# Coordinates and their embedding matrix moved to partitions 32 to 39 in a fused vision layer

**Profile.** How to read it: one execution, slowest core, us unless ns; L and a number is a source line. 1 busy time by engine, 2 the same in 40 slices (tenths; PEclk the granted TensorE clock), 3 DMA queues, 4 the chain that set the end, 5 groups by cost and what they waited for, 6 DMA issues and landing times.

```text
span 360.9 us, 7182 instructions
## 1 busy us (share of the span) xinstructions
PE 330.2 (91%) x1862; PEld 276.4 (77%) x1862; DVE 237.1 (66%) x472; ACT 207.9 (58%) x488; POOL 265.1 (73%) x296
## 2 busy tenths in 40 slices
PE   3999888888888759999999999999999999999994
PEld 2543345666656448889999999999999999999992
DVE  0122769767865897766677667766766676677665
ACT  1115873866765444656666656765666566656662
POOL 2000328998763445799999999999999999999992
PEclk9999999999999858999999999999999999999997
DMA  8930000010000004896464665674656746646202
GB/s 300 382 92 0 2 0 0 2 46 0 2 0 2 0 12 135 201 232 158 140 184 121 151 173 124 162 166 133 171 139 143 182 118 171 161 121 166 68 0 89
DMA packets 15580, 40.11 MB, mean 111 GB/s; under 512 B 2128, under 2 KB 11344, under 8 KB 15568
## 3 DMA queue, kind: packets, MB, share of 16 engines
q1 hardware_dynamic: 15568, 39.97, 41.6%
HBM read 38.76 MB, written 1.20 MB: 111 GB/s over the span
## 4 chain that ended last, share of the span: by engine, by line
POOL 28%; PE 22%; issue 18%; DVE 13%; ACT 9%; SPq 3%; DMA 2%; POOLq 2%; ACTq 1%; DVEq 1%
POOL hid L1043 23%; PE bank L343 5%; DVE prod L902 5%; POOL wl L1001 4%; ACT act_g L720 4%; SPq L313 2%; PE bank L406 2%; PE bank L415 2%; PE bank L437 2%; ACT wh L628 2%; DMA pat<-patches 1%; PE bank L426 1%; PE bank L460 1%; PE bank L366 1%; PE bank L372 1%
## 5 line engine op out<-in xcount | busy, mean ns | idle before, releaser
L1043 POOL TENSOR_TENSOR hid<-prod,pat 128x392 f32<-128x392 f32 x128 | 145.8, 1158 | 14.3 <-DVE prod L902 13.0
L908 DVE TENSOR_TENSOR hidl<-hid,hidh 128x392 fp32r<-128x392 f32 x132 | 92.6, 702 | 63.9 <-ACT hidh L726 63.9
L726 ACT ACTIVATE hidh<-hid 128x392 fp32r<-128x392 f32 x132 | 69.6, 527 | 69.2 <-POOL hid L1043 69.1
L519 PE MATMUL bank<-x2h,wh 128*128 128x392 f32 x264 | 94.0, 356 | 0.7 <-ACT logits L704 0.5
L521 PE MATMUL bank<-x2h,wl 128*128 128x392 f32 x264 | 91.1, 345 | 0.0
L520 PE MATMUL bank<-x2l,wh 128*128 128x392 f32 x264 | 90.8, 344 | 0.0
L902 DVE TENSOR_TENSOR prod<-bank,act_g 128x392 f32<-128x392 f32 x132 | 73.5, 557 | 2.6 <-ACT act_g L720 2.4
L720 ACT ACTIVATE act_g<-bank 128x392 f32<-128x392 f32 x132 | 64.6, 489 | 14.9 <-PE bank L521 12.6
L519 PEld LDWEIGHTS bank<-x2h,wh 128*128 128x128 f32 x264 | 50.3, 191 | 5.3 <-issue 0.9
L520 PEld LDWEIGHTS bank<-x2l,wh 128*128 128x128 f32 x264 | 50.5, 191 | 0.0
L521 PEld LDWEIGHTS bank<-x2h,wl 128*128 128x128 f32 x264 | 50.3, 190 | 0.0
(11 more groups left out here) (125 smaller groups left out, 408.9 us busy)
## 6 DMA issues: line engine op xcount, KB each, us to landing
pat<-gate_scratch SPq DMA_DIRECT2D x60, 392.0 KB, 5.2
wraw<-experts SPq DMA_DIRECT2D x33, 192.0 KB, 2.4
pat<-patches SPq DMA_DIRECT2D x3, 1176.0 KB, 12.5
pat<-gate_scratch SPq DMA_DIRECT2D x16, 98.0 KB, 2.8
pat<-patches SPq DMA_DIRECT2D x2, 588.0 KB, 4.8
out<-xman SPq DMA_DIRECT2D x4, 196.0 KB, 2.1
wts<-weights SPq DMA_DIRECT2D x1, 691.0 KB, 6.6
cst<-consts SPq DMA_DIRECT2D x1, 520.5 KB, 7.4
```

The costliest lines, as they stand in the source:

```text
L519: pe.matmul(b[:, 0:CW], wh[:, hs, a:a + P], x2h[:, c, :], start=True, stop=False)
L726: act.activation(hidh[:, c, :], hid[:, c % 2, :], ACT.Copy).then_inc(hidh_ready, 1)
L908: dve.tensor_tensor(hidl[:, c, :], hid[:, c % 2, :], hidh[:, c, :].bitcast(F32), ALU.subtract).then_inc(hidl_ready, 1)
L1043: pool.tensor_tensor(hid[:, c % 2, :], prod[:, c % 2, :], gate, ALU.mult).then_inc(hid_ready, 1)
```

**Timings so far.**

| what | value |
|---|---|
| median of 3 runs | 361.72 us (361.3 to 362.65) |
| the profiled execution's own time | 362.77 us |
| its span in the profile | 360.9 us |
| mean granted TensorE clock | 0.975 of full speed |
| busy: TensorE | 330.2 us (91%) |
| busy: TensorE weight loads | 276.4 us (77%) |
| busy: VectorE | 237.1 us (66%) |
| busy: ScalarE | 207.9 us (58%) |
| busy: GpSimd | 265.1 us (73%) |

**Computes.**

```python
x = patches @ W_patch + b_patch + pos_embed
coords = x @ W_coord + b_coord                 # 8 features
spinor = x @ W_spinor + b_spinor               # 4 features
K0 = jnp.sum(spinor * spinor, axis=-1)
x_manifold = coords @ W_embed + b_embed
x_enh = x_manifold * K0[..., None] + x
...                                            # layer norm, x_norm @ W_out + b_out
h = h + attention(layernorm(h))
h = h + experts(layernorm(h))                  # 2 shared experts, 64 routed ones, top 6
```

**Change tried.** The coordinates go to partitions 32 to 39 of SBUF. So that the other operands lie on the same partitions, `W_embed`, `b_patch` and the columns up to the coordinates' bias are loaded once more, 8 rows of 138 columns, into a tile of their own on partitions 32 to 39, by a new DMA issued between those of the weights and of the constants. TensorE and ScalarE each wait for it once, at the first chunk. Nothing else moves: the spinor stays on partitions 0 to 3, and the order of the instructions is the same.

```diff
-        coords = sb("coords", [DC, CH, CW])
+        coords = sb("coords", [CO_AT + DC, CH, CW])
+        wembed = sb("wembed", [CO_AT + DC, V_COORD + 1 - W_EMBED])
...
-        s_wo, wo_blank = sem("wo_in"), sem("wo_blank")
+        s_wo, wo_blank, s_embed = sem("wo_in"), sem("wo_blank"), sem("embed_in")
...
             sp.dma_start(wts[:, :], weights).then_inc(s_weights, 16)
+            sp.dma_start(wembed[CO_AT:CO_AT + DC, :], weights[0:DC, W_EMBED:V_COORD + 1]).then_inc(s_embed, 16)
             sp.dma_start(cst[:, :], consts).then_inc(s_consts, 16)
...
             def manifold(c):
 
                 pe.wait_ge(spinco_ready, c + 1)
-                pe.matmul(bA[c][:, 0:CW], w(W_EMBED, P, DC), coords[:, c, :], start=True, stop=True)
+                if c == 0:
+                    pe.wait_ge(s_embed, 16)
+                pe.matmul(bA[c][:, 0:CW], wembed[CO_AT:CO_AT + DC, 0:P], coords[CO_AT:CO_AT + DC, c, :], start=True, stop=True)
                 pe.matmul(bB[c][:, 0:CW], c_(C_ONES, P, DS), spin2[:, c, :], start=True, stop=True).then_inc(man_mm, 1)
...
             def take_spinco(c):
                 act.wait_ge(cs_mm, c + 1)
                 act.activation(spin2[:, c, :], bB[c][0:DS, 0:CW], ACT.Square, bias=w(V_SPIN, 1, DS))
-                act.activation(coords[:, c, :], bB[c][CO_AT:CO_AT + DC, 0:CW], ACT.Identity, bias=w(V_COORD, 1, DC)).then_inc(spinco_ready, 1)
+                if c == 0:
+                    act.wait_ge(s_embed, 16)
+                act.activation(coords[CO_AT:CO_AT + DC, c, :], bB[c][CO_AT:CO_AT + DC, 0:CW], ACT.Identity, bias=wembed[CO_AT:CO_AT + DC, V_COORD - W_EMBED:]).then_inc(spinco_ready, 1)
```

**Outcome.** Run time went down by 0.76%.

| | before | after |
|---|---|---|
| median of 5 runs | 361.88 us (361.3 to 362.96) | 359.19 us (358.9 to 360.09) |
| the profiled execution's own time | 362.77 us | 358.9 us |
| its span | 360.9 us | 357.1 us |

The ratio is 0.9924, with a 95% interval of 0.9901 to 0.9948: faster by 2.7 us or 0.76%. The forecast was 360.4 us, within half a per cent, in a range of 359.2 to 361.9 us.

A forecast was written before the change was run, and what follows sets the result against it. The prediction took TensorE to set the end where the change acts, up to about 37.5 us; four pairs saving 0.33 us each give 1.3 us, so 361.7 - 1.3 = 360.4 us, with a range of 359.2 to 361.9 us.

The forecast's parts named there:

- Where it acts: TensorE's chain, unbroken from 14.51 us to about 37.5 us: all four pairs are on it, 4 x 0.33 = 1.3 us.
- How much of a pair overlaps: Embedding product and spinor sum: last pass of one beside first of the other, four passes into three, 0.33 us a chunk.
- The false step: Value products on four column groups: 16 passes take 0.31 us, not 0.66 us, read as only neighbouring products' passes overlapping.
- an alternative: Embedding product and spinor sum: both passes overlap, gain 2.6 us, time 359.1 us; no separate chance given.
- Nothing lost behind it: Behind the four pairs: a chain of short waits shifts as a whole, with no loss expected.
- The added load: DMA queue ahead of the constants: issue costs about 0.44 us, delays later patches by that, probably hidden by TensorE's run.

**Why the prediction was right about the place and wrong about the size.**

**The main cause.** The change took 361.88 us to 359.19 us because two small products that follow each other on TensorE now run at the same time. One uses 8 rows of the array and the other 4; before, both lay on the array's first rows, and the pair took 1.51 us for each of four chunks. On different rows it takes 0.86 us. With everything of the change kept but both products on the same rows, the kernel took 362.16 us, level with the 362.2 us of the kernel before run beside it (ratio 0.9993, 0.9977 to 1.001), and the pair 1.51 us. With the spinor moved to other rows in place of the coordinates it took 359.36 us (ratio 0.9909, 0.9889 to 0.9929), and the pair 0.86 us.

The Trainium skill, "TensorE: Matmul & The Clock Gate", Part 3, states that matmuls on different row groups run at once, with starts about 4 ns apart. This trace agrees that they run at once: the starts are 0.01 us apart, the smallest step that the timeline shows, in both passes of a float32 product.

**Where it acts: right.** The prediction took the four pairs as part of TensorE's unbroken run, so that each would count. With rows apart for the last two chunks only, the kernel took 360.56 us, a ratio of 0.9954 (0.9936 to 0.9972), between no gain and all of it. The stretch from the first pair to the first expert product leaves out the differences at the start of an execution, and steps in the same way: 89.9 us in the kernel before, 89.8 us with the rows shared throughout, 88.7 us with two pairs apart, 87.5 us in the kernel after and 87.4 us with the spinor moved.

**How much of a pair overlaps: wrong, and this is the step that failed.** The prediction held that the two passes of one product stay in order and that only the last pass of the first product runs beside the first pass of the second: four passes become three, 0.33 us a pair, 1.3 us in all, 360.4 us. The trace after shows the four passes side by side two and two, in the time of two, which saves 0.65 us a pair. Four passes of 0.33 us one behind the other and 0.2 us around them make 1.51 us; two and the same 0.2 us make 0.86 us. (The 0.2 us: from the first pass to the second it is 0.44 us and from there to the next product 0.42 us, in place of 0.33.) On different rows one product isn't finished before the next is started: the records stand in the order first, second, first, second.

The false step came from how a row was read. The value products in attention stand on four column groups, and their 16 passes of 49 columns took 0.31 us on the chain. At 0.33 us for 392 columns a pass streams 49 columns in 0.04 us, so 16 in a row would be 0.66 us, and with only the neighbouring passes of two products side by side it would be nine steps, 9 x 0.04 = 0.37 us. That isn't far from 0.31 us, so the row didn't rule the reading out. But 0.31 us is not streaming alone: one such pass is recorded at 207 ns from start to end, five times its streaming. One block in the kernel before, on TensorE's timeline in windows that end at 68.13, 68.18, 68.22 and 68.30 us, tells the two apart (its first 0.07 us run beside the product ahead of it, so the chain counts 0.31 of its 0.38 us):

```profile
68.08 0.25 PE L426 MATMUL bank<-probsT,vimg 98*32 98x49 f32 x4
68.08 0.29 PE L426 MATMUL bank<-probsT,vimg 98*32 98x49 f32 x8
68.08 0.34 PE L426 MATMUL bank<-probsT,vimg 98*32 98x49 f32 x12
68.08 0.38 PE L426 MATMUL bank<-probsT,vimg 98*32 98x49 f32 x16
```

The passes come four at a time, one for each column group, and every further four add only 0.04 to 0.05 us, the streaming time of one. The fixed part is 0.21 us. So on column groups the overlap was complete in the kernel before already. Carried over to the rows, this would have forecast 2.6 us and 359.1 us, which the prediction named only as an alternative. The range of the prediction ended at 359.2 us, a hair above the measured 359.19 us, and the gain is 0.76%, where it held under 0.5% likeliest.

**Nothing lost behind it: nearly right.** The prediction expected the work behind the pairs to shift as a whole. From the first pair to the first expert product the profiled execution after needs 2.4 us less, not 2.6 us. The other 0.2 us is a new wait on ScalarE. Its timeline before and after, the last chunk's copy of the manifold product:

```profile
37.56 0.59 ACT L590 ACTIVATE xman<-bank,wts 128x392 f32<-128x392 f32 x1 [0.36 <-PE bank L367]
```

```profile
33.51 0.53 ACT L607 ACTIVATE rstd<-sq 128x392 f32<-128x392 f32 x1
33.95 0.57 ACT L596 ACTIVATE xman<-bank,wts 128x392 f32<-128x392 f32 x1
```

Before, ScalarE sat idle 0.36 us and took the pair's result 0.11 us after TensorE's next product had started (37.45 us). After, it comes from another activation, with no idle time, and starts 0.31 us after that point (33.64 us). Whoever speeds up one engine by 0.65 us a step should look at how much idle time its reader had: here 0.36 us.

**The added load: right that it is hidden, not in the reason.** The prediction let its issue delay the later patches and hid the delay behind TensorE's unbroken run. The issue took 0.54 us and put that of the second chunk's patches back from 3.21 to 3.73 us, but they landed at 13.2 us in both kernels. And the run was not unbroken in the profile after: TensorE, through with the first chunk earlier than in the profile before, waited 0.38 us for these patches. They landed no later than before, so nothing here lays the wait to the load. The kernel that kept the load but shared the rows was level with the one before, so no cost of the load shows; one above 0.1% lies outside that comparison's interval (0.9977 to 1.001).

**What stays open.** The medians differ by 2.7 us where the stretch from the first pair to the first expert product accounts for 2.4 us; the two-chunk kernel differs by 1.6 us where two pairs give 1.3 us. The intervals of the two ratios are 1.7 and 1.3 us wide, and these runs can't tell the rest from scatter. The profiled executions of before and after also differ by 1.19 us ahead of the first changed product: twelve passes over the first patches took 7.24 us in one and 5.73 us in the other. That this belongs to the single execution and not to the change is argued, not shown: the three other kernels with the added load took 7.10 us (shared rows), 6.67 us (spinor moved) and 6.05 us (two pairs apart) for them. It fits that the profiled execution of the kernel before was 0.9 us slower than its median and that of the kernel after 0.3 us faster, 1.2 us together. Why the first passes come 0.65 us apart in place of 0.33 us, and why for longer in some executions, stays open too.

**What to carry to other kernels.**

Where TensorE sets the end and two products that each use few rows follow each other, neither needing the other, place their operands on different groups of rows. Here these began at partitions 0 and 32, and the results went to two PSUM banks in every kernel: the second one's 0.66 us a chunk shrank to 0.01 us. To know from a profile how far products overlap, compare when successive ones start, and don't divide a block's length by their count, since the fixed part of a short block hides the rate. Then check that the engine that reads the result has idle time to take it sooner.

**What the hardware showed unexpectedly.**

A float32 product is recorded as two passes, and its second pass doesn't have to follow its first directly. On different rows, the passes of two products came as 27.91, 27.92, 28.35 and 28.36 us: the later product's first pass ran ahead of the earlier one's second. On the same rows both passes of one product went first: there the first product starts at 29.76 us and the second one only at 30.53 us, when both passes of the first had started.
